# Stacking copies shared between two issuing engines, projections ahead of scores, and a reordered first part, in a fused transformer block

**Trace summary.** One profiled execution on the slowest core, in us unless ns is written; L12 is line 12 of the kernel. 1 busy time (PEld: TensorE's weight loads), 2 busy tenths in 40 slices (PEclk: granted clock), 3 DMA queues, 4 the chain that ended last, 5 costly groups with the idle time before them and its releaser, 6 DMA issues. The chain is left out here.

```text
span 1546.6 us, 21528 instructions
## 1 busy us (share of the span) xinstructions
PE 1312.7 (85%) x6704; PEld 908.3 (59%) x6705; DVE 580.1 (38%) x1026; ACT 481.5 (31%) x866; POOL 363.9 (24%) x379
## 2 busy tenths in 40 slices
PE   2659796979697969798987988778999899989996
PEld 1446443434343434344876866657888688868884
DVE  2225263637363636453453612243222322232221
ACT  2312242424242424254332212243223222322221
POOL 6030202020202111100101357322222223223221
PEclk8655597969696979798998999889999999999998
DMA  9020303030303030302321474655333433343332
GB/s 161 10 66 17 76 8 82 1 82 2 82 1 82 8 75 10 74 2 70 129 102 48 51 123 42 133 179 142 54 61 59 124 54 61 61 122 58 60 59 35
DMA packets 72485, 103.21 MB, mean 67 GB/s; under 512 B 27286, under 2 KB 27542, under 8 KB 72292
## 3 DMA queue, kind: packets, MB, share of 16 engines
q1 hardware_dynamic: 53668, 64.99, 16.1%
q0 software_dynamic: 16448, 33.18, 13.5%
q10 hardware_dynamic: 2304, 4.20, 1.4%
HBM read 49.62 MB, written 27.37 MB: 50 GB/s over the span
## 5 line engine op out<-in xcount | busy, mean ns | idle before, releaser
L750 DVE TENSOR_REDUCE b_mx<-b_ring 128x1 f32<-128x512 f32 (+3 forms) x384 | 201.1, 553 | 210.8 <-PE b_ring L633 172.8
L714 ACT ACTIVATE b_e<-b_sc_t 128x512 f32<-128x512 f32 (+3 forms) x384 | 179.8, 488 | 228.0 <-PE b_sc_t L653 132.1
L630 PE MATMUL b_ring<-W 96*128 96x512 f32 (+3 forms) x384 | 155.1, 454 | 78.8 <-issue 78.8
L44 PE MATMUL e_ps_g<-W,e_xh 128*128 (+1 forms) x560 | 188.0, 418 | 14.3 <-DVE W L811 10.8
L44 PE MATMUL e_ps_y<-W,e_hh 128*128 (+1 forms) x560 | 183.0, 408 | 17.1 <-DVE e_hl L1546 11.4
L650 PE MATMUL b_sc_t<-W 97*128 97x512 f32 (+3 forms) x384 | 164.8, 455 | 25.3 <-ACT b_e L714 22.7
L650 PEld LDWEIGHTS b_sc_t<-W 97*128 97x128 f32 x384 | 77.5, 208 | 167.6 <-ACT b_e L714 115.9
L44 PE MATMUL e_ps_u<-W,e_xh 128*128 (+1 forms) x560 | 172.5, 389 | 0.0
L630 PEld LDWEIGHTS b_ring<-W 96*128 96x128 f32 x384 | 90.2, 245 | 86.2 <-issue 84.1
L1355 POOL DMA_INDIRECT v<-xn,e_pairs x54 | 63.1, 1169 | 316.8 <-issue 227.2
L1541 DVE TENSOR_TENSOR v<-e_ps_u,v 128x512 f32<-128x512 f32 x70 | 48.3, 690 | 224.7 <-PE e_ps_u L44 224.6
(11 more groups left out here) (203 smaller groups left out, 1817.0 us busy)
## 6 DMA issues: line engine op xcount, KB each, us to landing
W<-W SPq DMA_DIRECT2D x256, 64.0 KB, 2.0
stage<-in_w SPq DMA_DIRECT2D x14, 1024.0 KB, 11.0
W<-b_lo SPq DMA_DIRECT2D x128, 64.0 KB, 2.0
stage<-in_wg SPq DMA_DIRECT2D x7, 1024.0 KB, 10.4
out<-c_h SPq DMA_DIRECT2D x16, 256.0 KB, 2.1
xn<-c_xn SPq DMA_DIRECT2D x16, 256.0 KB, 2.0
v<-xn ACTq DMA_DIRECT2D x16, 256.0 KB, 4.9
out<-v POOLq DMA_DIRECT2D x16, 256.0 KB, 7.1
```

Source lines behind the costliest of these rows:

```text
L44: last = pe.matmul(out, l, r, start=(i == 0), stop=(i == len(terms) - 1))
L630: mm = pe.matmul(out[:, 0:w], q3t[0:KS, b, h, qt * P:(qt + 1) * P], k3t[0:KS, b, h, s:s + w], start=True, stop=not diag)
L714: act.activation(e[:, j % (2 * HPG), 0:w], sc_t[j % ST][:, 0:w], ACT.Exp, scale=SCALE).then_inc(ex, 1)
L750: dve.tensor_reduce(out, ring_bank(("score", what))[:, 0:w], AXX, ALU.max).then_inc(mx_ok, 1)
```

**Timings so far.**

- median of 3 runs: 1552.71 us (1550.39 to 1553.79)
- the profiled execution, its span: 1548.22 us, 1546.6 us
- TensorE matmuls busy: 1312.7 us, 85% of the span
- VectorE, ScalarE, GpSimd busy: 38%, 31%, 24%
- mean granted TensorE clock: 0.875 of full speed
- TensorE's waits in the set-up: 12.1 us for gathered rows (L205), and three of 4.3 us for scaled rows (L205)
- TensorE's waits before L630 from 60 to 680 us: 78.8 us in 14 waits, the longest 11.8 us
- TensorE's waits before L650 for `b_e` from 60 to 680 us: 22.0 us in 13 waits
- matmuls of `b_ring` at L630: 384, mean 454 ns
- addition L575, `lo` subtraction L579 on GpSimd: 1.27 us each
- indirect DMA issue on GpSimd (L1355): mean 1169 ns
- SyncE's stacking copies L543: 384 of 64 KB, 2.0 us from issue to landing

**Computes.**

```python
h = (emb[x] @ W + b) * sqrt(512)                     # 2 x 1024 tokens, 75 -> 512
h = h + attention(layernorm(h))                      # 16 heads of 32, causal
h = h + ffn(layernorm(h))                            # shared expert + top 3 of 7 experts

def attention(x):
    q, k, v = split(x @ W_qkv.T + b_qkv)             # per head
    q, k = rope(q), rope(k)                          # x * cos + rotated(x) * sin
    a = softmax(where(causal, NEG, q @ k.T * 32 ** -0.5))
    return (a @ v) @ W_out.T + b_out
```

**Patch.** In `phase_b`, the step "proj" loses its second half to a new step "split": `hi`, `lo` and the copies. SyncE issues the eight copies of `hi`; GpSimd computes `lo` and issues its four copies itself, with a semaphore of its own. The times of all steps within the unit are given as shares of the unit's attention work. The first unit's preparation has its "value" steps between the projections. In `phase_a`, TensorE's order is as shown below, and ScalarE's and VectorE's lists are put in the matching order (not shown). The zero fills and the load of `out_w` are issued after all embedding rows have been gathered.

```diff
@@ -133,6 +133,9 @@
                     if c == 1:
                         sp.dma_start(brow, t["qkv_b"].rearrange("(o n) -> o n", o=1)).then_inc(b_in, 16)
                 const["load"](sp)
+                for g in range(GT):
+                    sp.wait_ge(gathered[g], QT * 16)
+                const["clear"](sp)
                 sp.dma_start(keep["out_w"], t["out_w"].rearrange("(c p) n -> p c n", p=P)
                              ).then_inc(keep["out_w_in"], 16)
                 const["end"](sp)
@@ -164,13 +167,15 @@
                 for n in range(QT, TILES):
                     gather(n)
 
-                for g in range(GT):
+                def root_of(g):
                     at = slice(g * QT, (g + 1) * QT)
                     pool.wait_ge(sq_ok, (g + 1) * QT)
                     pool.tensor_scalar(var[:, at], ss[:, at], 1.0 / D, LN_EPS, ALU.mult, ALU.add).then_inc(var_ok, 1)
                     pool.wait_ge(var_ok, g + 1)
                     pool.tensor_tensor(rstd[:, at], var[:, at], nhalf[:, :], ALU.pow).then_inc(rstd_ok, 1)
 
+                for g in range(GT - 1):
+                    root_of(g)
                 for r in range(2):
                     for j in range(2):
                         pool.wait_ge((wqh_ok, wql_ok)[r], j + 1)
@@ -179,6 +184,7 @@
                         for k in range(2):
                             pool.tensor_copy(dst[:, :, k * HF:(k + 1) * HF], src[:, :, (1 - k) * HF:(2 - k) * HF]
                                              ).then_inc(wr_ok, 1)
+                root_of(GT - 1)
                 pool.wait_ge(wr_ok, 8)
 
             @block.tensor
@@ -239,25 +245,25 @@
                 pe.wait_ge(const["made"], 2)
                 turn("w", 0)
                 turn("r", 0)
-                for n in range(0, 4):
-                    embed(n)
+                def embeds(g):
+                    for n in range(g * QT, (g + 1) * QT):
+                        embed(n)
+
+                embeds(0)
                 combine(0)
                 turn("r", 1)
+                combine(1)
+                embeds(1)
                 turn("s", 0)
-                for n in range(4, 8):
-                    embed(n)
-                combine(1)
                 turn("r", 2)
+                combine(2)
+                embeds(2)
                 turn("s", 1)
-                for n in range(8, 12):
-                    embed(n)
-                combine(2)
-                turn("r", 3)
-                turn("s", 2)
-                for n in range(12, 16):
-                    embed(n)
                 combine(3)
                 bias()
+                turn("r", 3)
+                embeds(3)
+                turn("s", 2)
                 turn("s", 3)
 
             @block.scalar
...
@@ -419,6 +425,7 @@
         hi_ok = sem("hi_ok")
         lo_ok = sem("lo_ok")
         stacked = [[[sem(f"stacked{j}{k}{b}") for b in range(BATCH)] for k in range(2)] for j in range(2)]
+        low_in = [[[sem(f"low_in{j}{k}{b}") for b in range(BATCH)] for k in range(2)] for j in range(2)]
         v_ps = sem("v_ps")
         v_ok = sem("v_ok")
         smax = sem("smax")
@@ -443,7 +450,7 @@
         NH = HPG * NB
         RECS = 8
         PROJ = 2 * NQ
-        STACK = 3 * HPG * 16
+        STACK, LOWS = 2 * HPG * 16, HPG * 16
         pieces = [(qt, h, s) for qt in range(TPB) for h in range(HPG) for s in range(0, (qt + 1) * P, QB)]
         NM = len(pieces)
 
@@ -459,26 +466,28 @@
 
         def prepare():
 
-            out = [(1.6, ("proj", p)) for p in range(PROJ)]
-            for p, (qt, h, s) in enumerate(pieces):
-                out.append((0.1 + min(QB, (qt + 1) * P - s) * 1.05e-3, ("score", p)))
-            return out + [(0.3, ("combine", 0)), (1.5, ("maxima", 0))]
+
+            out = [(t, ("proj", p)) for p, t in enumerate((0.0, 0.05, 0.12, 0.2))]
+            out += [(t, ("split", p)) for p, t in enumerate((0.08, 0.13, 0.22, 0.32))]
+            for k, (start, end) in enumerate(((0.28, 0.48), (0.50, 0.91))):
+                own = [p for p, (qt, _, _) in enumerate(pieces) if qt // SPB == k]
+                cost = [0.25 + min(QB, (pieces[p][0] + 1) * P - pieces[p][2]) / QB for p in own]
+                for i, p in enumerate(own):
+                    out.append((start + (end - start) * sum(cost[:i]) / sum(cost), ("score", p)))
+            out += [(0.92, ("combine", 0)), (0.925, ("maxima", 0))]
+            return sorted(out, key=lambda step: step[0])
 
         def attend(with_next):
 
-            FROM, TO = 0.02, 0.93
-            ready = prepare() if with_next else [(1.0, ("out_w", c)) for c in range(DC)]
-            total = sum(c for c, _ in ready)
+            ready = prepare() if with_next else [(0.1 + 0.2 * c, ("out_w", c)) for c in range(DC)]
             work = sum(QB - offset(i) for i in range(NB))
-            plan, done, at, parts = [], 0.0, 0.0, []
+            plan, at, parts = [], 0.0, []
             for i in range(NB):
                 for h in range(HPG):
                     plan.append(("score_t", i * HPG + h))
                     at += (QB - offset(i)) / HPG / work
-                    while ready and done + ready[0][0] <= total * (at - FROM) / (TO - FROM) + 1e-6:
-                        c, s = ready.pop(0)
-                        done += c
-                        plan.append(s)
+                    while ready and ready[0][0] <= at:
+                        plan.append(ready.pop(0)[1])
                     if h == 1 and i > 0:
                         plan.append(("weigh", i - 1))
                     elif h == HPG - 1 and i > 0:
@@ -493,7 +502,7 @@
 
         users = []
         for _, (kind, what) in prepare():
-            if kind == "combine":
+            if kind in ("combine", "split"):
                 continue
             users += [("proj", 2 * what), ("proj", 2 * what + 1)] if kind == "proj" else [(kind, what)]
 
@@ -504,24 +513,27 @@
 
         def units(step):
 
-            n_value = 0
-            for k, (_, (kind, what)) in enumerate(prepare()):
+            value = iter(range(TILES))
+            first = [("proj", 0), ("proj", 1), ("value", next(value)), ("split", 0), ("value", next(value)),
+                     ("proj", 2), ("split", 1), ("value", next(value)), ("proj", 3), ("value", next(value)),
+                     ("split", 2), ("value", next(value)), ("value", next(value)), ("split", 3)]
+            for i, (kind, what) in enumerate(s for _, s in prepare() if s[0] not in ("proj", "split")):
+                if i % 2 == 0 and i // 2 < TILES - 6:
+                    first.append(("value", next(value)))
+                first.append((kind, what))
+            for kind, what in first:
                 step(kind, what, *every[0])
-                if k >= PROJ and (k - PROJ) % 2 == 0 and n_value < TILES:
-                    step("value", n_value, *every[0])
-                    n_value += 1
-            assert n_value == TILES
             for now, after in zip(every, every[1:] + [None]):
                 for kind, what in attend(after is not None):
                     step(kind, what, *(now if kind in ("score_t", "weigh", "sum", "norm", "out_w") else after))
 
-        def before(n, b, p):
+        def before(n, b, p, landed, per):
 
             j, k = p % 2, p // 2
             if k > 0:
-                return stacked[j][0][b], STACK * (n // 2 + 1)
+                return landed[j][0][b], per * (n // 2 + 1)
             if n > 0:
-                return stacked[j][1][1 - b], STACK * ((n - 1) // 2 + 1)
+                return landed[j][1][1 - b], per * ((n - 1) // 2 + 1)
             return None
 
         def out_w_room(r, c):
@@ -538,19 +550,14 @@
                     dst = (q3t, k3t)[j]
                     at = slice(k * QB, (k + 1) * QB)
 
-                    def send(src, row):
+                    sp.wait_ge(hi_ok, n * PROJ + p + 1)
+                    for row in (0, 1 if j == 0 else 2):
                         for h in range(HPG):
                             sp.dma_start(dst[row * DK:(row + 1) * DK, b, h, at].bitcast(F32),
-                                         src[h * DK:(h + 1) * DK, j, :].bitcast(F32)).then_inc(stacked[j][k][b], 16)
-
-                    sp.wait_ge(hi_ok, n * PROJ + p + 1)
-                    send(hi, 0)
-                    send(hi, 1 if j == 0 else 2)
-                    sp.wait_ge(lo_ok, n * PROJ + p + 1)
-                    send(lo, 2 if j == 0 else 1)
+                                         hi[h * DK:(h + 1) * DK, j, :].bitcast(F32)).then_inc(stacked[j][k][b], 16)
 
                 def step(kind, what, n, b, g):
-                    if kind == "proj":
+                    if kind == "split":
                         stack(n, b, what)
                     elif kind == "maxima":
                         sp.wait_ge(mxt_ok, n + 2)
@@ -573,11 +580,19 @@
                         p, j = what, what % 2
                         pool.wait_ge(rotated, n * 2 * PROJ + 2 * PROJ + 2 * p + 2)
```

(56 more changed lines are left out.)

**Effect.** The edit saved 6.4% of the run time.

The changed kernel takes 1453.78 us (median of four runs, 1451.24 to 1457.09), the kernel before 1553.25 us beside it (1550.39 to 1555.16). The ratio is 0.9362, with a 95% interval of 0.9334 to 0.939: 99.5 us less by the medians. Executions more than 1.5% above the fastest of the same kernel are left out of every ratio: two of the four of the kernel with the new order and all copies on SyncE, and one of the five of the kernel with the fills first.

A forecast was written before the change was run, and what follows sets the result against it. The attention was taken as bound by TensorE, which stops in every unit for the stacks. 1552.7 - 80 (seven units) - 14 (set-up) - 10 (first preparation) gave about 1448 us, range 1410 to 1495.

The forecast's parts named there:

- One queue sets the waits: Attention, every unit: TensorE stops for stacks while SyncE issues copies, 5.02 us high and 2.49 us low per projection.
- the longer chain: Attention units: GpSimd's additions, subtractions and four issues take some 7 us per projection, the last low copies landing near 36 us.
- 80 us in seven units: Attention: of some 20 us to win per unit, 11 to 12 us are won, 80 us for seven.
- 11 of waits and 9 of low clock per unit: Attention, before the change: wait gaps of 10.9 us and about 8.7 us of busy time stretched by low clock.
- The set-up, 14 us: Set-up: gathered-row wait mostly goes, three waits of 4.3 us are covered, an exposed end remains; 14 us net.
- The wait of 12.1 us for gathered rows: Set-up: these 12.10 us mostly go, as fills and the weight load no longer stand in front of the rows.
- The first preparation, 10 us: First preparation: value products cover TensorE's wait of 11.75 us, winning 10 us.
- The way named for a slower kernel: Attention: GpSimd issues at 2.5 us per copy, 50 us chain per unit, about 1580 us; slower was given 0.04.

**Why the prediction was right, and where its terms were off.**

The main cause of the gain is that the issuing of the stacking copies no longer runs through one engine, with the steps ordered so that what is left of it is covered. On the new set-up, the attention as before took 1527.05 us (ratio to the kernel before 0.9854). With the low copies moved to GpSimd in the old order it took 1488.24 us (0.9593), with the new order but all copies on SyncE about 1516 us (0.9771), with both 1453.78 us (0.9362). In ratios times 1552 us that is 41 us for the sharing alone, 13 us for the order alone with an interval of some 10 us about it, and 76 us for both: some 22 us come only from the two together. The sharing's 41 us have the 10 us already taken off that GpSimd's drain costs (below). TensorE's idle time in the attention, read from one execution of each, says the same: 88.5 us with the attention as before, 81.9 us with the order alone, 48.8 us with the sharing alone, 24.4 us with both.

**One queue sets the waits: right.** The prediction said that SyncE's issuing, 5.02 + 2.49 us per projection, holds TensorE in every unit. With the new order and all copies on SyncE, the scores started 1.5 us after SyncE had issued the second projection's last copy, and waited 5.99 us. The DMA engines were not the limit: their busy share in the window of the copies was 0.40 with one issuer and is 0.58 with two, and a low copy lands in 2.3 us instead of 2.0. The Trainium skill says the same in "Perfetto Trace Analysis", section "DMA Optimizations": where descriptor generation is the bottleneck, balancing the DMAs across the engines that can issue them may help. The traces here agree, with 41 us for the move alone.

Two more things came with the move. The low copies got a semaphore of their own, so that ScalarE and GpSimd no longer wait for all twelve copies of the projection before, and this was not run without the second issuer. But in the unit read from the kernel before, SyncE was free for no more than 0.05 us between its copies, so a semaphore alone had nearly nothing to win there. And the prediction named GpSimd as the longer chain, at 7 us per projection against some 5 us on SyncE. It was not: GpSimd took 4.8 us per projection, SyncE 5.3 us (21.0 us for four), and the score that still waits is released by a copy of SyncE.

**80 us in seven units: right in sum (74.7 us), but by luck: two wrong parts cancelled.** The prediction took 11 of waits and 9 of low clock per unit, and left 5 and 3 of them: 41 us of waits and 40 us of clock for seven units. Measured were 65.5 us of idle time and 9.2 us of busy time. The waits went further because it priced GpSimd's issue at 1.2 us, the mean of indirect DMAs of 128 rows. GpSimd issued a plain copy of 32 rows in 0.5 us (2.0 us for four), and the first scores' wait in a unit is 3.75 us once, about 1.5 us in three units and under 1 us in three. So 58 us of the waits for the stacks went. Another 9 us went from TensorE's waits for ScalarE, 22.7 us before and 13.9 us after, for which the prediction had no term. They came with the new order: the wait where a unit's projections begin is 1.5 us in the three kernels with the new order and 3.08 us in the three with the old one. The clock went the other way: the prediction expected nearly 6 of the 8.7 us that it costs in a unit to come back, and the 9.2 us are 1.3 us per unit.
**The set-up, 14 us: under-sized, measured 21.7 us.** The step that failed is twofold. The prediction gave back 11 of 25 us of waits, for the last transposes and GpSimd's last root standing exposed at the end. But the waits there are 1.9 and 2.0 us, less than the 4.3 and 4.4 us in these places before; idle time fell by 17.2 us, from 44.0 to 26.8 us, though one wait of 4.4 us stayed that it counted as covered. And it had no term for the clock: TensorE's busy time fell by 4.5 us, from 41.2 to 36.7 us, with the mean granted clock at 0.86 instead of 0.74. The wait of 12.1 us for gathered rows, put down to the zero fills and the load of the output weights, went as predicted. With these transfers early again, 6.81 us of it came back and the set-up took 8.3 us more, so the rest of that wait is covered by the new order.

**The first preparation, 10 us: right in size, 11.3 us, but not by the value products alone.** The prediction had them cover the 11.75 us in which TensorE waited for the first stacks, and 0.18 us is left. With the value products between the projections and all copies on SyncE, 4.71 us of the wait stay, and the stretch is 6.5 us shorter than before. With the sharing alone 7.47 us stay, and it is 3.7 us shorter. It takes both.

The terms as measured are 21.7 + 11.3 + 74.7 - 10.0 = 97.7 us less; the parts without any change of code took 6.5 us more in the one profiled execution, which gives its 91.2 us. The way named for a slower kernel, GpSimd issuing at 2.5 us per copy, did not occur: it took 0.5 us.

**What to carry to other kernels.**

When one engine issues many small copies on the way of a product, count its issuing time (0.62 us per copy on SyncE, 0.5 us on GpSimd here) against the work that can cover it, and try a second issuer and an order with more distance together: of 76 us the issuer alone gave 41 and the order alone 13. Price a copy by copies of its own shape: on GpSimd a plain transfer of 128 rows in the experts' part took 0.95 us to issue in the mean, an indirect one of 128 rows 1.0 to 1.6 us, and a plain copy of 32 rows 0.5 us.

**What the runs showed of the hardware that was not expected.**

- GpSimd's drain at the end of a block is there when GpSimd has issued DMAs in it: 0.05 us with none, in three kernels, and 10.51 us with 128 copies, in the three kernels that had them, though the last of them had landed 80 us earlier in the kernel after. What sets its length stays open. The number of DMAs alone does not: it was 1.5 to 2.0 us at the end of the set-up with 16 gathers, and 6.2 us at the end of the experts' part with 172 DMAs, most of them indirect. Whether fewer and larger copies would shorten it wasn't tried.
- The clock can stay low for long under work. In the first preparation of the kernel after, the granted clock is 0.50 for the whole 59.4 us, that is 1.2 GHz, with TensorE busy for 54.96 us of them. In the kernel before it is 0.50 from 110 to 150 us, with TensorE busy in all of them by the profile. In most full windows of the attention it is 1.00. The Trainium skill, "TensorE: Matmul & The Clock Gate", section "Part 1: The HAM clock gate", lets the clock rise after sustained activity; these stretches do not bear that out by busy time alone, and what they lacked stays open.
- The clock also falls in every unit where the projections come, in six of the seven units after waits of no more than 1.6 us each. How long it stays low varies within one execution. In the kernel with the new order and all copies on SyncE three units took 72 to 75 us and two 90 us, with the same 378 matmuls. The first of the long ones has TensorE busy for 79.1 us at a mean clock of 0.66, where a shorter one has 60.8 us at 0.86, and from 315 to 355 us it is busy throughout at 0.50 to 0.51. The executions of this kernel spread by 40 us; that such stretches make the spread is likely, not shown.
